# Expert loop of a gated attention and mixture-of-experts kernel: the gate product moved to VectorE, the input rounding to ScalarE, four row buffers

### What is the reference?

```python
x = x + tanh(g_xattn) * attention(layernorm(x), ctx, ctx, ...)
# expert layer, on t = layernorm(x)
scores = softmax(t @ Wg.T)                 # 8 experts
top2, renormalised -> comb                 # one weight per token and expert
for e in range(8):
    h = t @ W1[e].T + b1[e]                # 256 -> 1024
    a, b = split(h, 2)                     # 512 and 512
    g = a * sigmoid(b)
    out += (g @ Wo.T + bo) * comb[..., e:e+1]
x = x + tanh(g_ffn) * out
```

### Which lines change?

The gate product (`gated`) moves from GpSimd to VectorE and is done one tile late, between the two bias additions of the next tile. The rounding to `xs_hi` moves from VectorE to ScalarE (`high_part`). The gated rows get four buffers, two of them in space that held routing tables, with four row ids and four store semaphores. The 16 additions of the output bias move into the loop, one after every second tile from tile 5 on. GpSimd keeps the indirect DMAs alone. TensorE's wait for a free bank of the linear half is the same as before in effect, written without the head start of two.

```diff
@@ -178,8 +178,8 @@
         lower_expert = sb("lower_expert", [P, EXPERTS, EXPERTS])
         routed_ids = sb("routed_ids", [P, ROUTED])
         pair_ids = sb("pair_ids", [P, TILES])
-        return_row = sb("return_row", [P, 2])
-        return_id = sb("return_id", [P, 2], U32)
+        return_row = sb("return_row", [P, SLOTS4])
+        return_id = sb("return_id", [P, SLOTS4], U32)
 
         tmp = x_t[:, 0, 0]
         mix = x_t[:, 1]
@@ -213,6 +213,7 @@
 
         count = sb("count", [P, EXPERTS])
         tables = k_blk1[:].rearrange("p m n -> p (m n)")
+        gated_rows = [hidden[:, 0], hidden[:, 1], tables[:, 0:HID], tables[:, HID:2 * HID]]
         fill = tables[:, 0:128].rearrange("p (e t) -> p e t", e=EXPERTS)
         base_mul = tables[:, 128:192].rearrange("p (e f) -> p e f", e=EXPERTS)
         past = tables[:, 192:192 + ROUTED * EXPERTS].rearrange("p (i e) -> p i e", e=EXPERTS)
@@ -311,7 +312,7 @@
         linear_biased = sem("linear_biased")
         sig_ready = sem("sig_ready")
         hidden_ready = sem("hidden_ready")
-        hidden_stored = [sem(f"hidden_stored{s}") for s in range(2)]
+        hidden_stored = [sem(f"hidden_stored{q}") for q in range(SLOTS4)]
         gathered = [sem(f"gathered{s}") for s in range(SLOTS4)]
         mix_ready = sem("mix_ready")
         second_weighted = sem("second_weighted")
@@ -418,8 +419,8 @@
                 sp.dma_start(picked[q], returned_view[:, bass.ds(t, 1)].rearrange("p o k h -> p (o k) h")).then_inc(gathered[q], 16)
 
 
-            for s in range(2):
-                sp.wait_ge(hidden_stored[s], 16 * ((ROUTED + 1 - s) // 2))
+            for q in range(SLOTS4):
+                sp.wait_ge(hidden_stored[q], 16 * ((ROUTED + SLOTS4 - 1 - q) // SLOTS4))
             for q in range(SLOTS4):
                 fetch(q, q)
             with sp.Fori(0, TILES // SLOTS4 - 1) as r:
@@ -435,7 +436,6 @@
         @block.gpsimd
         def _(pool):
 
-            pool.sem_inc(hidden_ready, SLOTS2)
 
 
             for m in (ident, ident_bf, causal, lower_expert, earlier):
@@ -566,21 +566,14 @@
                     nc.gpsimd.memset(zeros[:, EXPERT_COL:ROW], 0.0).then_inc(zeros_ready, 1)
                     ramp(zeros[:, PAIR_COL:EXPERT_COL], [[0, 1]], base=NOWHERE, rows=0).then_inc(zeros_ready, 1)
 
-            def gated(i, s):
-
-                pool.wait_ge(linear_biased, i + 1 + SLOTS2)
-                pool.wait_ge(sig_ready, i + 1)
-                nc.gpsimd.tensor_tensor(hidden[:, s], hidden[:, s], sig[:, s], ALU.mult).then_inc(hidden_ready, 1)
-
-            def give_back(i, s):
+            def give_back(i, q):
                 pool.wait_ge(hidden_ready, i + 1 + SLOTS2)
                 pool.wait_ge(id_ready, i + 1)
-                nc.gpsimd.indirect_dma_start(returned, bass.IndirectOffsetOnAxis(return_id[:, s:s + 1], 0), hidden[:, s], None,
-                                             bounds_check=RETURN_ROWS - 1, oob_is_err=False).then_inc(hidden_stored[s], 16)
+                nc.gpsimd.indirect_dma_start(returned, bass.IndirectOffsetOnAxis(return_id[:, q:q + 1], 0), gated_rows[q], None,
+                                             bounds_check=RETURN_ROWS - 1, oob_is_err=False).then_inc(hidden_stored[q], 16)
 
             for i in range(ROUTED):
-                gated(i, i % 2)
-                give_back(i, i % 2)
+                give_back(i, i % SLOTS4)
 
         @block.scalar
         def _(act):
@@ -754,14 +747,22 @@
             for n in range(6, 8):
                 late_parts(n)
 
+            def high_part(i, s):
+
+                act.wait_ge(xs_turned, i + 1)
+                act.wait_ge(a_done, i + 1)
+                nc.scalar.activation(xs_hi[:, s], ps_x[s], ACT.Copy).then_inc(xs_hi_ready, 1)
+
             def gate(i, s):
                 act.wait_ge(gate_biased, i + 1 + SLOTS2)
                 nc.scalar.activation(sig[:, s], sig[:, s], ACT.Sigmoid).then_inc(sig_ready, 1)
 
-            gate(0, 0)
+            high_part(0, 0)
             with act.Fori(0, ROUTED // 2) as r:
                 for s in range(2):
-                    gate(r * 2 + s + 1, 1 - s)
+                    high_part(r * 2 + s + 1, 1 - s)
+                    gate(r * 2 + s, s)
+            gate(ROUTED - 1, 0)
 
             def turned_mix(t, s):
                 act.wait_ge(mix_turned, t + 1)
@@ -778,7 +779,7 @@
 
             dve.sem_inc(xs_lo_ready, SLOTS2)
             dve.sem_inc(gate_biased, SLOTS2)
-            dve.sem_inc(linear_biased, SLOTS2)
+            dve.sem_inc(hidden_ready, SLOTS2)
             dve.sem_inc(mix_ready, SLOTS4)
             dve.sem_inc(y_ready, SLOTS2)
             for s in range(2):
@@ -1065,20 +1066,24 @@
             for n in range(4, 8):
                 late_rests(n)
 
-            def input_parts(i, s):
-
-                dve.wait_ge(xs_turned, i + 1)
-
-                dve.wait_ge(a_done, i + 1)
-                nc.vector.tensor_copy(xs_hi[:, s], ps_x[s]).then_inc(xs_hi_ready, 1)
+            def input_parts(i, q):
+                s = q % 2
+
                 dve.wait_ge(xs_hi_ready, i + 1)
                 nc.vector.tensor_tensor(xs_lo[:, s], ps_x[s], xs_hi[:, s].bitcast(F32), ALU.subtract).then_inc(xs_lo_ready, 1)
 
-                nc.vector.scalar_tensor_tensor(return_row[:, s:s + 1], xs[s][:, EXPERT_COL:EXPERT_COL + 1], tile_expert[:, bass.ds(i, 1)],
+                nc.vector.scalar_tensor_tensor(return_row[:, q:q + 1], xs[s][:, EXPERT_COL:EXPERT_COL + 1], tile_expert[:, bass.ds(i, 1)],
                                                xs[s][:, PAIR_COL:PAIR_COL + 1], ALU.not_equal, ALU.add).then_inc(row_known, 1)
 
-            def biased(i, s, stores):
-
+            def gated(i, q):
+
+                dve.wait_ge(linear_biased, i + 1)
+                dve.wait_ge(sig_ready, i + 1)
+                nc.vector.tensor_tensor(gated_rows[q], gated_rows[q], sig[:, q % 2], ALU.mult).then_inc(hidden_ready, 1)
+
+            def biased(i, q, stores, first=False):
+
+                s = q % 2
                 e = dve.value_load(tile_expert_id[0:1, bass.ds(i, 1)], min_val=0, max_val=EXPERTS - 1)
 
                 dve.wait_ge(b1_loaded, 5 * 16)
@@ -1087,26 +1092,39 @@
                 dve.wait_ge(hidden_ready, i + 1)
                 nc.vector.tensor_tensor(sig[:, s], ps[:, 2 * s + 1], b1_gate[:, bass.ds(e, 1)].rearrange("p o h -> p (o h)"),
                                         ALU.add).then_inc(gate_biased, 1)
+                if not first:
+                    gated(i - 1, (q - 1) % SLOTS4)
                 dve.wait_ge(a_done, i + 1 + SLOTS2)
 
                 if stores is not None:
-                    dve.wait_ge(hidden_stored[s], stores * 16)
-                nc.vector.tensor_tensor(hidden[:, s], ps[:, 2 * s], b1_linear[:, bass.ds(e, 1)].rearrange("p o h -> p (o h)"),
+                    dve.wait_ge(hidden_stored[q], stores * 16)
+                nc.vector.tensor_tensor(gated_rows[q], ps[:, 2 * s], b1_linear[:, bass.ds(e, 1)].rearrange("p o h -> p (o h)"),
                                         ALU.add).then_inc(linear_biased, 1)
 
                 dve.wait_ge(row_known, i + 1)
-                nc.vector.tensor_scalar(return_id[:, s:s + 1], return_row[:, s:s + 1], tile_skipped[:, bass.ds(i, 1)], None,
+                nc.vector.tensor_scalar(return_id[:, q:q + 1], return_row[:, q:q + 1], tile_skipped[:, bass.ds(i, 1)], None,
                                         ALU.add).then_inc(id_ready, 1)
 
+            def add_ffn_bias(t):
+                xr = x_all[:, bass.ds(t, 1)].rearrange("p o d -> p (o d)")
+                nc.vector.scalar_tensor_tensor(xr, fbo_b[:], weight_sum[:, bass.ds(t, 1)], xr, ALU.mult, ALU.add).then_inc(bias_added, 1)
+
             input_parts(0, 0)
-            for s in range(2):
-                input_parts(s + 1, 1 - s)
-                biased(s, s, None)
-            with dve.Fori(1, ROUTED // 2) as r:
-                for s in range(2):
-                    input_parts(r * 2 + s + 1, 1 - s)
-                    biased(r * 2 + s, s, r)
-            biased(ROUTED - 1, 0, ROUTED // 2)
+            for q in range(SLOTS4):
+                input_parts(q + 1, (q + 1) % SLOTS4)
+                biased(q, q, None, first=q == 0)
+            with dve.Fori(1, ROUTED // SLOTS4) as r:
+                for q in range(SLOTS4):
+                    input_parts(r * SLOTS4 + q + 1, (q + 1) % SLOTS4)
+                    biased(r * SLOTS4 + q, q, r)
+                    if q % 2:
+                        add_ffn_bias(r * 2 - 2 + q // 2)
+            for i in range(ROUTED // SLOTS4 * SLOTS4, ROUTED):
+                if i + 1 < ROUTED:
+                    input_parts(i + 1, (i + 1) % SLOTS4)
+                biased(i, i % SLOTS4, i // SLOTS4)
+            gated(ROUTED - 1, (ROUTED - 1) % SLOTS4)
+            assert 2 * (ROUTED // SLOTS4 - 1) == TILES
 
             def combine(t, q, turn):
 
@@ -1121,9 +1139,6 @@
                                                ALU.mult, ALU.add).then_inc(mix_ready, 1)
 
 
```

(12 more changed lines are left out.)

### What did one profiled run look like?

One profiled execution on the slowest core, in us unless ns is written; L12 is line 12 of the kernel. 1 busy time (PEld: TensorE's weight loads), 2 busy tenths in 40 slices (PEclk: granted clock), 3 DMA queues, 4 the chain that ended last, 5 costly groups with the idle time before them and its releaser, 6 DMA issues.

```text
span 390.4 us, 6794 instructions
## 1 busy us (share of the span) xinstructions
PE 326.4 (84%) x1637; PEld 250.9 (64%) x1638; DVE 272.8 (70%) x699; ACT 122.5 (31%) x214; POOL 170.4 (44%) x180
## 2 busy tenths in 40 slices
PE   2967998998899799868317999999999999159987
PEld 2545676776667578757315777777777777048666
DVE  2166568384758377496922999999989998947663
ACT  2436474266326534223130221111111222012221
POOL 4246126033204533276720677777777777500000
PEclk9999998998999898695656999999999999859999
DMA  5690030012003112167869233333433332066882
GB/s 156 192 299 3 0 109 1 2 23 85 3 0 97 67 56 73 49 217 200 285 182 244 82 105 117 124 117 131 135 122 104 122 109 73 9 260 215 260 257 74
DMA packets 30860, 46.42 MB, mean 119 GB/s; under 512 B 3564, under 2 KB 23416, under 8 KB 30841
## 3 DMA queue, kind: packets, MB, share of 16 engines
q1 hardware_dynamic: 24640, 32.09, 28.1%
q0 software_dynamic: 4656, 12.66, 8.5%
q10 hardware_dynamic: 1544, 1.45, 1.2%
HBM read 30.37 MB, written 17.65 MB: 123 GB/s over the span
## 4 chain that ended last, share of the span: by engine, by line
PE 29%; DMA 22%; DVE 17%; issue 13%; POOL 10%; ACT 3%; SPq 3%; DVEq 1%; ACTq 1%; POOLq 0%
DMA routed_g<-qo_t,return_id 11%; POOL qo_t L573 8%; PE ps L1277 5%; PE ps L1507 5%; PE ps L1307 4%; PE ps L1335 3%; PE ps L1291 3%; PE ps L1262 3%; DMA w_rows<-in_L_ffn_b 3%; DMA w_rows<-routed_g 2%; DMA x_all<-in_x 2%; DVE row_max L826 2%; DVE xm L818 2%; PE ps L1234 2%; DVE work_hi L831 1%
## 5 line engine op out<-in xcount | busy, mean ns | idle before, releaser
L1472 PE MATMUL ps<-w_parts,xs_hi 128*128 x312 | 100.2, 417 | 2.2 <-DVE xs_lo L1075 1.9
L1472 PEld LDWEIGHTS ps<-w_parts,xs_hi 128*128 128x128 f32 x312 | 54.6, 191 | 20.7 <-issue 12.8
L759 ACT ACTIVATE sig<-sig 128x512 f32<-128x512 f32 x39 | 24.6, 632 | 110.0 <-DVE sig L1088 110.0
L573 POOL TENSOR_TENSOR qo_t<-qo_t,sig 128x512 f32<-128x512 f32 x39 | 50.5, 1294 | 18.8 <-DVE return_id L1098 17.1
L578 POOL DMA_INDIRECT routed_g<-qo_t,return_id x39 | 39.8, 1020 | 31.4 <-POOL qo_t L573 30.3
L1472 PE MATMUL ps<-w_parts,xs_lo 128*128 x156 | 49.4, 398 | 0.0
L518 POOL TENSOR_TENSOR w_parts<-work_lo,w_parts 128x512 fp32r<-128x512 f32 x16 | 20.9, 1307 | 36.9 <-ACT work_lo L652 36.8
L826 DVE TENSOR_REDUCE row_max<-ps 128x8 f32<-128x512 f32 x32 | 21.9, 684 | 17.3 <-PE ps L1277 17.2
L1472 PEld LDWEIGHTS ps<-w_parts,xs_lo 128*128 128x128 f32 x156 | 29.8, 191 | 6.5
L1088 DVE TENSOR_TENSOR sig<-ps,w_rows 128x512 f32<-128x512 f32 x39 | 26.9, 689 | 7.9 <-POOL qo_t L573 4.5
L1507 PE MATMUL ps<-fwo_t,sig 128*128 128x256 f32 x128 | 31.8, 395 | 0.0
(11 more groups left out here) (181 smaller groups left out, 578.6 us busy)
## 6 DMA issues: line engine op xcount, KB each, us to landing
w_rows<-in_L_ffn_W SPq DMA_DIRECT2D x8, 1024.0 KB, 6.6
w_rows<-routed_g SPq DMA_DIRECT2D x16, 512.0 KB, 4.5
bo_wide<-routed_x SPq DMA_DIRECT2D x20, 130.0 KB, 2.1
v_blk<-routed_x SPq DMA_DIRECT2D x19, 130.0 KB, 2.1
x_all<-in_x SPq DMA_DIRECT2D x4, 512.0 KB, 8.5
b_linear<-in_L_ffn_b SPq DMA_DIRECT2D x4, 512.0 KB, 4.9
w_rows<-in_L_ffn_b SPq DMA_DIRECT2D x1, 2048.0 KB, 10.3
out<-qo_t SPq DMA_DIRECT2D x16, 128.0 KB, 2.6
```

The costliest lines, as they stand in the source:

```text
L573: nc.gpsimd.tensor_tensor(hidden[:, s], hidden[:, s], sig[:, s], ALU.mult).then_inc(hidden_ready, 1)
L759: nc.scalar.activation(sig[:, s], sig[:, s], ACT.Sigmoid).then_inc(sig_ready, 1)
L1472: last = nc.tensor.matmul(bank, xpart[:, s, d], wpart[:, bass.ds(e, 1), d, w].rearrange("p o n -> p (o n)"), start=(k == 0 and d == 0), st ...
```

### What were the times without the change?

| what | value |
|---|---|
| median of 3 runs | 391.47 us |
| the profiled execution's own time | 392.16 us |
| its span in the profile | 390.4 us |
| busy in the span: TensorE, VectorE, ScalarE, GpSimd | 326.4, 272.8, 122.5, 170.4 us |
| first and last matmul of the expert loop start | 206.97 and 332.55 us |
| busy in 260 to 280 us: TensorE, VectorE, ScalarE, GpSimd | 19.97, 18.70, 3.79, 14.96 us |
| granted TensorE clock in 260 to 280 us | 1.00 |
| L1077, first tile, with GpSimd at rest | 0.21 us |
| L1077, mean in the loop | 0.79 and 0.83 us (two slots) |
| mean of L1073, L1075, L1088, L1094, L1098 (VectorE) | 0.42, 0.42, 0.69, 0.69, 0.20 us |
| mean of L759 (ScalarE, sigmoid) | 0.63 us |
| mean of L1125 (VectorE, output bias), 16 of them from 334.27 to 342.37 us | 0.51 us |
| VectorE, first operation of the last stage (L1116) | 343.96 us |

### What was expected?

GpSimd bound the loop before; TensorE should afterwards, at about 2.98 us a tile. Loop gain 5.5 us and end gain 2.3 us sum to 7.8, less half a microsecond for VectorE collisions: 384.2 us, range 380.5 to 389.

### What happened to the run time?

Change in run time: +2.9%.

The changed kernel is slower: a median of 402.78 us (399.12 to 403.30) against 391.25 us for the kernel before, timed beside it. The ratio is 1.029 with a 95% interval of 1.0235 to 1.0345. The prediction was 384.2 us in 380.5 to 389. The execution profiled after took 402.52 us, with a span of 400.8 us against 390.4.

What follows compares the result with a forecast made beforehand.

Steps and rivals of the forecast that it cites:

- some 1.1 us of work a tile: Expert loop: ScalarE's work after the change, put at some 1.1 us a tile.
- The way to a slower kernel that the prediction held for the strongest: Loop: VectorE, with ScalarE's rounding ahead of `xs_lo` and biases, needs 3.25 us a tile, 394 us; slower had chance 0.05.
- GpSimd sets the pace before, TensorE needs 2.98 us a tile: Expert loop: GpSimd's round takes 3.13 us before; afterwards TensorE should set the pace at about 2.98 us a tile.
- 125.6 less 5.5: Expert loop: 0.15 us saved on each of 37 tiles behind the start gives 5.5 us.
- VectorE needs 2.8 us a tile: Expert loop: VectorE's operations after the change, counted starts to starts, about 2.8 us a tile, close behind TensorE.
- the 0.6 us: Expert loop: VectorE gets time back as its one-column operation falls from 0.73 to 0.21 us with GpSimd at rest.
- The hold itself: Expert loop: VectorE's one-column operation at L1077 lasts until GpSimd's product ends, 295.64 against 295.62 us.
- The end: Behind the loop: fetches about 4.5 us after the last matmul instead of 6.8, some 2.3 us less.
- The bias sums were said to cost nothing in the loop: Output biases stood in idle time before; moving them into the loop neither gains nor costs much.

### Why was the prediction wrong?

**The main cause.** The kernel became slower, 402.78 us against 391.25, because ScalarE loads function tables inside the expert loop, 38 times at 1.28 us. With the rounding on ScalarE, each round of its loop (two tiles) is copy, sigmoid, copy, sigmoid, and the built program holds a table load in front of the first copy and the first sigmoid. With the loop cut so that each round begins with the sigmoid, the same operations in the same order, no load was left in the loop, and the kernel took 389.17 us instead of 402.78. With the gate product put back on GpSimd the kernel took 403.63 us with the loads and 390.42 us without them, so neither the product on VectorE nor its lateness is to blame. In the trace of the changed kernel, the turned rows waited 1.1 us for the load in every second tile, and TensorE then stood idle, for 0.74 us in the tiles shown. It stood idle 13.0 us before the hidden layer's matmuls, against 1.7 us with the loads out. The loop took 138.5 us in place of 125.6 before, and 124.4 with the loads out.

**The step that failed.** The prediction gave ScalarE "some 1.1 us of work a tile" and left it there. It had 0.63 us of sigmoid and 0.38 us of rounding, and 1.28 us of loads a tile on top, for which the sum had no term. Those 2.3 us are still less than the 2.98 us that TensorE was to need for a tile. What cost time is where the load stands: behind the sigmoid and ahead of the rounding, so that the turned rows, `xs_lo` and TensorE all wait for it. The load of the other kind, ahead of the sigmoid, fell in time in which ScalarE had nothing to do. The way to a slower kernel that the prediction held for the strongest named ScalarE's rounding ahead of each `xs_lo`, but gave its cost to VectorE, at 394 us.

The Trainium skill, ScalarE: Activation LUTs, section on table sets, states that cheap functions such as copy are in every set. The trace agrees: the second rounding of each round ran behind a sigmoid with no load between them, and in the cut loop all of them did. So the copy does not need the load; the load stands where a copy begins the round. The Trainium skill, ScalarE activation tables: per-element evaluation and per-set limits, section on table sets in the compiler and the runtime, states that the loads are placed block by block, which fits a load that returns in every round; these runs show only where the loads stand, not how they are chosen.

**GpSimd sets the pace before, TensorE needs 2.98 us a tile: right.** With four buffers, the loads out and the product on GpSimd, a tile still took 3.13 us from one product to the next, and GpSimd stood idle ahead of its products for only 0.6 us in 60. With the product on VectorE, the loads out and either the bias sums or the read of the expert number off VectorE's path, a tile took 3.02 and 3.00 us and the loop 120.3 and 120.1 us; the prediction had 125.6 less 5.5, or 120.1. The changed kernel itself never came to this pace.

**VectorE needs 2.8 us a tile: too low.** With the loads out alone VectorE set the pace itself, at 3.14 us a tile, and the loop gained only 1.2 us of the 5.5. It gained the same 1.2 us with the product back on GpSimd, so moving the product had brought nothing yet. The prediction's sum had counted operations, and their size was right: with the loads out they come to 2.7 us a tile, start to start (two tiles of 6.29 us less 0.87 us of idle time). It had no term for the read of the expert number into a register, 0.31 us, and the register work of 0.19 us behind it. Before the change most of that time was hidden: VectorE's one-column operation was held until GpSimd's product ended, and the sequencer read the number meanwhile. When the hold went and the operation fell from 0.8 to 0.2 us, the read came into sight. The prediction counted the 0.6 us in full, and about half of it was there: in the kernel with the loads out VectorE stood idle 12.4 us, or 0.3 us a tile, before the gate's bias addition, with no other engine to wait for. With the number read earlier, ahead of `xs_lo`, this idle time was 0.0 us in 222 to 322 us.

The hold itself was read rightly. The Trainium skill, SBUF — State Buffer, section on its two separate sides, states that a VectorE instruction with two inputs in SBUF and a GpSimd instruction that reads SBUF compete for a shared port pair, which the one that starts first holds for its whole instruction. The traces agree: the operation, which has two inputs in SBUF, takes 0.21 us with GpSimd at rest and ends with GpSimd's product (295.64 and 295.62 us before the change) when both run.

**The end: the direction was right, the size too large.** The prediction had the time from the last matmul to the fetches of the gated rows fall by 2.3 us. From the end of the last matmul to the fetches it took 6.85 us before and 5.11 us after, 1.7 us less. The last tile's rows were ready at 348.1 us, but GpSimd was still at the indirect DMA of the tile before until 349.0 us.

**The bias sums were said to cost nothing in the loop: wrong once VectorE was the bound.** While ScalarE's loads held the loop, they stood in VectorE's idle time. With the loads out, putting them back behind the loop brought its length from 124.4 to 120.3 us, and the kernel took 385.18 us, 0.983 of the time before. Behind the loop no cost of theirs can be told: the last stage began 3.90 us behind the fetches, against 3.57 and 3.91 us in two kernels with the sums in the loop.

### What carries over to other kernels?

Before a second function goes onto ScalarE inside a loop, look at the built program for table loads in the loop's body, and ask what waits behind each. If one of the two functions can run behind the other without a load, as the copy did behind the sigmoid here, begin the round with the other one and run it once ahead of the loop. Before an engine is given more work, count what its sequencer does as well (register reads, register work), and ask which present wait hides it. Work that fills idle time behind a loop costs little there; moved into the loop, it can make its engine the next bound.

### What was not expected of the hardware?

- A table load took 1.283 us every time, and the rounding behind it began 0.01 us after its end (282.85 and 282.86 us). The Trainium skill, ScalarE: Activation LUTs, section on what a load costs, gives the same 1,283 ns and about 1,380 ns of drain on top for a switch to a different set; in these traces no such drain shows on either side of the load, which itself began 0.01 us behind the sigmoid. Whether each of the 38 loads changed the set, no run here shows.
- A read of one number from SBUF into a register of VectorE's sequencer took 0.305 us in the median and ran beside the operation before it: put ahead of `xs_lo` it cost nothing visible, put ahead of the gate's bias addition it left VectorE idle for up to 0.6 us.
- The seven kernels do the same work ahead of the loop, and yet its first product came at 204.4 to 210.0 us in their profiled executions, so a loop's length in the trace tells small changes better than the total does.
